# Node groups redistributed over the stages of a graph kernel, and attention weights kept short

**Profile.** One profiled execution on the slowest core, in us unless ns is written; L12 is line 12 of the kernel. 1 busy time (PEld: TensorE's weight loads), 2 busy tenths in 40 slices (PEclk: granted clock), 3 DMA queues, 4 the chain that ended last, 5 costly groups with the idle time before them and its releaser, 6 DMA issues. The chain is left out here.

```text
span 3454.5 us, 54326 instructions
## 1 busy us (share of the span) xinstructions
PE 2369.7 (69%) x13252; PEld 1790.1 (52%) x13252; DVE 2364.8 (68%) x7373; ACT 2039.4 (59%) x6253; POOL 2127.0 (62%) x2026
## 2 busy tenths in 40 slices
PE   7867774799947677773877777666566667786430
PEld 4523332466625556552766566544366657776330
DVE  7779991444459878995766677799644469978441
ACT  5724343677712189995877777699744458874110
POOL 7747772677330076645775777577577677701776
PEclk9989997899969988886988888787678889987555
DMA  6745555777539945544877788789787699943221
GB/s 183 226 128 162 163 161 120 236 248 246 178 92 318 279 147 172 176 157 132 244 222 223 248 269 270 228 280 279 224 221 221 176 264 274 254 129 100 82 89 41
DMA packets 521817, 678.87 MB, mean 197 GB/s; under 512 B 98911, under 2 KB 285670, under 8 KB 521505
## 3 DMA queue, kind: packets, MB, share of 16 engines
q1 hardware_dynamic: 455202, 549.18, 51.3%
q0 software_dynamic: 65856, 125.82, 13.8%
q10 hardware_dynamic: 446, 0.40, 0.0%
HBM read 398.69 MB, written 280.39 MB: 197 GB/s over the span
## 5 line engine op out<-in xcount | busy, mean ns | idle before, releaser
L1511 POOL DMA_INDIRECT xg<-r_d,src_row x392 | 429.0, 1095 | 166.9 <-issue 115.8
L1511 POOL DMA_INDIRECT xg<-x_d,src_any x392 | 415.6, 1060 | 150.2 <-issue 116.2
L266 POOL DMA_INDIRECT look<-table_d,ids x196 | 200.8, 1024 | 317.7 <-DVEq L1799 207.7
L2900 POOL DMA_INDIRECT out<-x_f,out_row x196 | 202.6, 1034 | 176.4 <-DVE x_f L2966 117.6
L1137 POOL DMA_INDIRECT xd<-in_x,ids x196 | 218.5, 1115 | 69.2 <-issue 51.8
L1511 POOL DMA_INDIRECT xg<-g_d,src_any x196 | 200.2, 1021 | 76.5 <-issue 51.5
L727 POOL DMA_INDIRECT rows_d<-row,slot_i x196 | 194.1, 990 | 69.4 <-issue 56.0
L2626 ACT ACTIVATE term_c<-term_c,inv_deg 128x128 f32<-128x128 f32 x392 | 124.9, 392 | 130.5 <-DVE term_c L2642 130.5
L2274 ACT ACTIVATE term_c<-xg,scale 128x128 f32<-128x128 f32 x392 | 125.3, 395 | 129.1 <-DMA xg<-r_d,src_row 68.5
L2240 PE MATMUL m_ps_c<-w_L_gnn_Wr,term_t_c 128*128 128x128 f32 x784 | 125.0, 309 | 107.3 <-ACT m_c L2265 107.1
L2186 DVE TENSOR_TENSOR_SCAN agg_t_c<-flags_c,agg_t_c,t_ps_c 128x512 f32<-128x512 bf16 x144 | 183.4, 1273 | 1.0 <-PE t_ps_c L2568 1.0
(11 more groups left out here) (510 smaller groups left out, 8368.6 us busy)
## 6 DMA issues: line engine op xcount, KB each, us to landing
flags_c<-cont_d SPq DMA_DIRECT2D x245, 128.0 KB, 4.9
xm<-rows_d SPq DMA_DIRECT2D x49, 512.0 KB
m_d<-m_c SPq DMA_DIRECT2D x98, 256.0 KB, 4.2
r_d<-r_c SPq DMA_DIRECT2D x98, 256.0 KB
m_in_c<-m_d SPq DMA_DIRECT2D x98, 256.0 KB
x_c<-x_d SPq DMA_DIRECT2D x98, 256.0 KB, 4.0
e_c<-rows_d SPq DMA_DIRECT2D x98, 256.0 KB
g_d<-g_f SPq DMA_DIRECT2D x50, 258.0 KB, 5.0
```

The costliest lines, as they stand in the source:

```text
L266: pool.indirect_dma_start(out=look[:, t, :], out_offset=None, in_=table_d[:, :], in_offset=bass.IndirectOffsetOnAxis(ap=ids[:, 0, t:t + 1] ...
L1511: pool.indirect_dma_start(out=xg[:, n % SC, k, 0:width], out_offset=None, in_=table, in_offset=bass.IndirectOffsetOnAxis(ap=rows[:, t:t + ...
L2900: pool.indirect_dma_start(out=out[:, :], out_offset=bass.IndirectOffsetOnAxis(ap=out_row[:, t:t + 1], axis=0), in_=x4[:, n % SF, k, :], in ...
```

**Starting point.**

| what | before |
|---|---|
| timed median of 3 | 3459.02 us |
| the profiled execution's own time | 3456.55 us |
| its span | 3454.5 us |
| PE busy | 2369.7 us (69%) |
| DVE busy | 2364.8 us (68%) |
| ACT busy | 2039.4 us (59%) |
| POOL busy | 2127.0 us (62%) |
| moved by DMA | 678.87 MB, mean 197 GB/s |

**Task.**

```python
# network 0: attention over edges, softmax by segment of dst, two heads of 64 values
alpha = einsum('ehc,ehc->eh', q, k) / sqrt(C)
ea = exp(alpha - segment_max(alpha, dst)[dst])
attn = ea / (segment_sum(ea, dst)[dst] + 1e-16)
out = segment_sum((v + e) * attn[:, :, None], dst)      # then + x @ W_skip, then a norm: x1
# network 1: three convolutions; between networks: x2 = norm(x1 + ...)
# network 2: two layers of
z = leaky((h[src] + e) @ W1.T summed over dst / deg + where(iso, h @ W3.T, h @ W2.T))
# u = x2 + network 2 ; network 3 needs u . w_attn for the logits; out = norm(...)
```

**Change tried.**

- Attention weights of the first softmax are split into three bf16 parts that sum to the f32 value and kept as six rows. The aggregation loads six rows per group, and PE spreads them over the 128 partitions with a product with a 0/1 matrix; DVE reads that product from PSUM. Before, each group loaded an f32 copy into all 128 partitions.
- In the aggregation the sum of squares is accumulated by four ACT instructions of 128 columns, in place of one of 512 columns and a DVE reduction.
- The dense block treats 34 groups in place of 48. The 14 groups that leave it have `x1` made in the first softmax block, the norm to `x2` in passes 1 and 2 (one per six steps), and the rest in pass 4 (one per two steps).
- In the dense block the product with `w_attn`, a POOL multiply and a DVE reduction before, is four fused DVE instructions.
- 32 look-ups go to the end of the edge block, 32 stay in the softmax block, and 132 (before 164) are in the dense block.

```diff
-        attn_d = dram("attn_d", [2, SLOTS])
+        attn_d = dram("attn_d", [6, SLOTS], BF16)
...
-        LOOKED = 32
+        LOOKED_E, LOOKED = 32, 64
...
+        LATE = 14
...
-        COUNTED = 36
+        COUNTED, FLAGGED, AHEAD_X = 36, 50, LATE + FILLED
...
+                    for t in range(LOOKED_E):
+                        look_up(pool, t)
+                    pool.wait_ge(looked.sem, looked.at(LOOKED_E))
...
+                    for t in range(LOOKED_E, LOOKED):
...
+                    for j in range(FLAGGED, FLAGGED + FX):
+                        early_load(sp, j)
+                    for j in range(FLAGGED, AHEAD_X):
+                        if j + FX < AHEAD_X:
+                            early_load(sp, j + FX)
+                        early_store(sp, j)
+                    for s in range(FO):
+                        sp.wait_ge(p_out[s].sem, p_out[s].at(len(range(s, AHEAD_X, FO))))
...
-                    carry_pe(pe, o_ps[0], most, 2, LONG - 1, 0, 0)
-                    carry_pe(pe, o_ps[1], seen, 2, 0, 1, 2)
-                    carry_pe(pe, o_ps[2], most, 3, LONG - 1, 0, 4)
-                    carry_pe(pe, o_ps[3], seen, 3, 0, 1, 6)
+                    early(0, 3)
+                    carry_pe(pe, o_ps, most, 2, LONG - 1, 0, 0)
+                    early(3, 6)
+                    carry_pe(pe, o_ps, seen, 2, 0, 1, 2)
+                    early(6, 8)
+                    carry_pe(pe, o_ps, most, 3, LONG - 1, 0, 4)
+                    early(8, 11)
+                    carry_pe(pe, o_ps, seen, 3, 0, 1, 6)
...
+                    for q in range(FLAGGED, AHEAD_X + 3):
+                        if q == FLAGGED + 6:
+                            act.wait_ge(weighed.sem, weighed.at(1))
+                            act.activation(given_l[:, 0:2, :], given_l[:, 0:2, :], ACT.Exp).then_inc(turned.sem, 1)
+                        early_act(act, q, FLAGGED, AHEAD_X, nx_ps, early_ps)
...
-                    climb(dve, most, given_l, 2, o_ps[0], 1)
-                    hand_back(dve, seen, most, 2, o_ps[1], 3)
+                    climb(dve, most, given_l, 2, o_ps, 1)
+                    for j in range(FLAGGED, FLAGGED + 2):
+                        early_dve(dve, j)
+                    hand_back(dve, seen, most, 2, o_ps, 3)
+                    for j in range(FLAGGED + 2, FLAGGED + 4):
+                        early_dve(dve, j)
                     dve.tensor_tensor(given_l[:, 0:2, :], given_l[:, 0:2, :], seen[:, 0:2, :], ALU.subtract).then_inc(weighed.sem, 1)
                     dve.wait_ge(turned.sem, turned.at(1))
-                    add_up(dve, most, given_l, 3, o_ps[2], 5)
-                    hand_back(dve, seen, most, 3, o_ps[3], 7)
+                    add_up(dve, most, given_l, 3, o_ps, 5)
+                    for j in range(FLAGGED + 4, FLAGGED + 7):
+                        early_dve(dve, j)
...
+                        dve.tensor_copy(share[:, j, :, :], seen[:, 0:2, :]).then_inc(steps_v.one(), 1)
+                        settled(dve)
+                        if j < 2:
+                            dve.tensor_tensor(seen[:, 0:2, :], seen[:, 0:2, :], share[:, j, :, :], ALU.subtract).then_inc(steps_v.one(), 1)
+                            settled(dve)
                     dve.sem_inc(results.sem, 1)
+                    for j in range(FLAGGED + 7, FLAGGED + 10):
+                        early_dve(dve, j)
...
-                            for v in range(2):
-                                sp.dma_start(attn_b[v * 64:(v + 1) * 64, s, :], attn_d[v, n * G:(n + 1) * G].partition_broadcast(64)).then_inc(g_in[s].sem, 16)
+                            sp.dma_start(attn_6[:, s, :], attn_d[:, n * G:(n + 1) * G]).then_inc(g_in[s].sem, 16)
...
+                    def spread_shares(n):
+
+                        pe.wait_ge(g_in[n % SG].sem, g_in[n % SG].at(4 * (n // SG + 1)))
+                        if n >= 2:
+                            pe.wait_ge(weighted.sem, weighted.at(n - 1))
+                        pe.matmul(w_ps[n % 2][:, :], heads[0:6, :, :].rearrange("p a c -> p (a c)"), attn_6[:, n % SG, :], start=True, stop=True).then_inc(spread_out.sem, 1)
...
-                            act.activation(flat(sq[:, n % 2, :, :]), y_ps[n % 3][:, :], ACT.Square).then_inc(squared.sem, 1)
+                            for k in range(K):
+                                made = act.activation(sq[:, n % 2, k, :], y_ps[n % 3][:, chunk(k)], ACT.Square, accum_out=sums[:, n % 2, k:k + 1])
+                            made.then_inc(squared.sem, 1)
...
-                            dve.tensor_tensor(v_in[:, s, :], v_in[:, s, :], attn_b[:, s, :], ALU.mult).then_inc(weighted.sem, 1)
+                            dve.wait_ge(g_in[s].sem, g_in[s].at(4 * (n // SG + 1)))
+                            dve.wait_ge(spread_out.sem, spread_out.at(n + 1))
+                            dve.tensor_tensor(v_in[:, s, :], w_ps[n % 2][:, :], v_in[:, s, :], ALU.mult).then_inc(weighted.sem, 1)
...
-                            dve.tensor_reduce(ss[:, n % 2, :], sq[:, n % 2, :, :], AX.X, ALU.add).then_inc(steps_v.one(), 1)
-                            settled(dve)
-                            dve.tensor_scalar(ss[:, n % 2, :], ss[:, n % 2, :], 1.0 / D, EPS, ALU.mult, ALU.add).then_inc(spread_ready.sem, 1)
+                            dve.tensor_scalar(ss[:, n % 2, :], sums[:, n % 2, :], 1.0 / D, EPS, ALU.mult, ALU.add).then_inc(spread_ready.sem, 1)
...
-        NG = -(-N // G) - FILLED
+        assert FILLED <= (2 * STEPS_H + STEPS_T - 18) // 3 + 1 and 2 * (LATE - 1) + 16 <= STEPS_E and 6 * LATE + 6 <= 2 * STEPS_H
+        NG = -(-N // G) - AHEAD_X
...
-                    dve.tensor_reduce(dotk[:, g % 2, :], dotw[:, g % 2, :, :], AX.X, ALU.add).then_inc(attended_sum.sem, 1)
+                    for k in range(K):
+                        made = dve.tensor_tensor_reduce(out=dotw[:, g % 2, k, :], in0=u[:, g % 3, k, :], in1=a0[:, k, :], scale=1.0, scalar=0.0,
+                                                        op0=ALU.mult, op1=ALU.add, accum_out=dotk[:, g % 2, k:k + 1])
...
-                    pool.tensor_tensor(dotw[:, g % 2, :, :], u[:, g % 3, :, :], a0[:, :, :], ALU.mult).then_inc(attended.sem, 1)
...
+            def half_of(T, phase):
+
+                m, late = divmod(T - phase - 3, 6)
+                return m if late == 0 and 0 <= m < LATE else -1
...
+                m = half_of(T, -3)
+                if m >= 0:
+                    if m >= 1:
+                        sp.wait_ge(h_y2.sem, h_y2.at(m))
+                    sp.dma_start(x_h[:, :, :], node_rows(x1_d, SLOTS + m * G)).then_inc(hx_in.sem, 16)
+                m = half_of(T, 6)
+                if m >= 0:
+                    sp.wait_ge(h_x2.sem, h_x2.at(m + 1))
...
+                m = half_of(T, 2)
+                if m >= 0:
+                    act.wait_ge(h_y2.sem, h_y2.at(m + 1))
+                    if m >= 1:
+                        act.wait_ge(hx_out.sem, hx_out.at(m))
+                    for k in range(K):
+                        made = act.activation(x2_h[:, k, :], y2_h[:, k, :], ACT.Square, accum_out=ss_h[:, k:k + 1])
+                    made.then_inc(h_squared.sem, 1)
+                m = half_of(T, 3)
+                if m >= 0:
+                    act.wait_ge(h_squared.sem, h_squared.at(m + 1))
+                    act.activation(root_h[:, :], ss_h[:, :], ACT.Sqrt, bias=eps_all[:, 0:1], scale=1.0 / D).then_inc(h_rooted.sem, 1)
+                m = half_of(T, 5)
+                if m >= 0:
+                    act.wait_ge(h_inv.sem, h_inv.at(m + 1))
+                    for k in range(K):
+                        made = act.activation(x2_h[:, k, :], y2_h[:, k, :], ACT.Copy, scale=inv_h[:, k:k + 1])
+                    made.then_inc(h_x2.sem, 1)
...
+                m = half_of(T, 1)
+                if m >= 0:
+                    dve.wait_ge(hx_in.sem, hx_in.at(m + 1))
+                    if m >= 1:
+                        dve.wait_ge(h_x2.sem, h_x2.at(m))
+                    dve.tensor_tensor(y2_h[:, :, :], x_h[:, :, :], b3_mid[:, :, :], ALU.add).then_inc(h_y2.sem, 1)
+                m = half_of(T, 4)
+                if m >= 0:
+                    dve.wait_ge(h_rooted.sem, h_rooted.at(m + 1))
+                    dve.reciprocal(inv_h[:, :], root_h[:, :]).then_inc(h_inv.sem, 1)
...
+                        def late_of(T, phase):
+
+                            j, odd = divmod(T - phase, 2)
+                            return j if odd == 0 and 0 <= j < LATE else -1
...
+                                sp.dma_start(x_l[:, j % 7, :, :], node_rows(x2_d, SLOTS + j * G)).then_inc(lx_in[j % 7].sem, 16)
+                            j = late_of(T, 15)
+                            if j >= 0:
+                                sp.wait_ge(l_g1_rows.sem, l_g1_rows.at(j + 1))
+                                sp.wait_ge(l_logit.sem, l_logit.at(j + 1))
```

(73 more changed lines are left out.)

201 lines of the change are left out of this document (157 added, 44 removed).

**Effect.** The kernel now needs 3.2% less time.

The changed kernel takes 3351.25 us (median of 8 runs, 3334.78 to 3357.95) against 3459.25 us (median of 8, 3451.77 to 3463.64): a ratio of 0.9684, 95% interval 0.9665 to 0.9704, or 108 us less.

What follows compares the result with a forecast made beforehand. ACT and DVE were taken to bound the dense block, DMA with DVE the aggregation, and gathers passes 1, 2 and 4. Terms -98 - 38 + 20 + 12 + 20 + 1 gave about -83 us: 3376 us, 8 in 10 between 3335 and 3425.

Steps and rivals of the forecast that it cites:

- Dense block, forecast -98: Dense block: fourteen groups fewer at some 7.7 us each save 108 us, 10 us come back, net about -98 us.
- fused dot products on DVE would cost 10 us: Dense block: four fused instructions per remaining group add 0.5 to 0.8 us to DVE, making it the limit near 8 us.
- Aggregation, forecast -38: Aggregation: less DMA volume and no DVE reduction take 49 groups from 4.0 to about 3.2 us each, -38 us.
- both limits fall together: Aggregation: DMA engines full and DVE right behind; both drop to about 3.2 us a group, with room on PE and ACT.
- Passes 1, 2 and 4, forecast +32: Gather passes: moved groups' work costs +12 us in passes 1 and 2 and +20 us in pass 4.
- the one that made DVE the limit of pass 4: Pass 4: 6 us of DVE work per two steps, atop 2.7 us a step, makes DVE just the limit: +20 us.
- charged 12 us with no row behind it: Passes 1 and 2: 14 small norms added where gathers already pace them, +12 us.
- First softmax, forecast +20: First softmax: 14 first norms, about 60 us of ACT work in a 65 us block, plus split and stores: +20 us.
- the overlap: First softmax: norms woven into the chain of short steps use mostly idle ACT, so about 60 us of work adds +20.
- Look-ups, forecast 0 to +3: End of the edge block: 32 look-ups fit behind its gathers, 0 to +3 us.

**Why the prediction held, and where its terms were off.**

The forecast was 3376 us, 83 us less than before, within 3335 to 3425; the kernel takes 3351.25 us, 108 us less (ratio 0.9684). Two terms were right, two large ones were wrong in opposite directions, and one was missing. That the sum came within 25 us is in part luck: 24.5 us too little for the first softmax stand against 32 us charged to passes where nothing was paid.

**The main cause is that 14 of 48 node groups left a block that takes 7.6 us per group, and were paid for at 3.2 us.** The dense block went from 401.4 to 296.6 us, 104.8 us less. The stages that took the groups over grew by 44.5 us in the first softmax and by nothing clear of the spread in passes 1, 2 and 4. That is about 60 of the 118 us between the two traced executions; the aggregation gives 39 and the start of pass 1 gives 14. A kernel that moves 7 groups instead of 14 confirms it: its dense block is 54.3 us longer, its softmax 24.5 us shorter, its passes 1 to 4 are not shorter (1125.7 us against 1119.7), and it takes 3377.93 us (ratio 0.9764), 28 us over the changed kernel.

**Dense block, forecast -98, measured -104.8.** The saving of 7.7 us a group was right. The whole block was put at 385 us and took 401.4, which does not touch the difference. The step that failed is that fused dot products on DVE would cost 10 us by making DVE the limit, at 8 us a group. The step is 7.71 us after (254.4 us for 33 steps) against 7.60 before, and ACT is still the busier engine (47.0 of 50 us, DVE 44.3 to 44.5). Four fused products were priced at their durations, 0.28 us each and a read-out. But a later one starts before the earlier one has ended; DVE in order of time in the kernel after:

```profile
1474.39 0.29 DVE L1814 CUSTOM_DVE_ANT_0 dotw_n<-u_n,a 128x128 f32<-128x128 f32 x1
1474.61 0.08 DVE L1814 DVE_READ_ACCUMULATOR2_ANT dotk_n<- 128x1 f32 x1
1474.61 0.28 DVE L1814 CUSTOM_DVE_ANT_0 dotw_n<-u_n,a 128x128 f32<-128x128 f32 x1
...
1475.24 0.16 DVE L1817 SCALAR_TENSOR_TENSOR shift_4n<-moments_n,inv_n 128x4 f32<-128x4 f32 x1
```

The four take 0.85 us from the first start (1474.39) to the next instruction (1475.24), not 4 x (0.29 + 0.08) = 1.48. The Trainium skill, page "VectorE: DVE Perf Modes", section "The DRAIN you can't avoid", states that the pipeline empties between two operations but that "A next op that is not held starts earlier"; by that, what an instruction adds is the distance between starts, and this trace agrees, with 0.21 to 0.22 us between the starts of instructions that last 0.28 to 0.29. The reduction that they replace has to be priced the same way; in the kernel before:

```profile
1602.36 0.69 DVE L1753 TENSOR_REDUCE dotk_n<-dotw_n 128x4 f32<-128x512 f32 x1
1602.96 0.15 DVE L1754 SCALAR_TENSOR_TENSOR shift_4n<-moments_n,inv_n 128x4 f32<-128x4 f32 x1
```

It took 0.60 us, so DVE got 0.25 us a group more, a third to a half of the 0.5 to 0.8 forecast, and stayed below ACT. With the product back on POOL the block took 299.6 us, no less than 296.6; but POOL's multiply held up some DVE instructions there, and the five kernels with the very same dense block differ by 9 us (290.5 to 299.7), so a cost of a few us is neither shown nor excluded.

**Aggregation, forecast -38, measured -38.9.** It was said that the DMA engines were full (share 1.06) with DVE right behind, and that both limits fall together, from 4.0 to 3.2 us a group. (From first to last scan a group took 3.8 us before and 3.0 after: both levels were set too high, their difference was right.) That is what the runs show. With the f32 weights loaded into all partitions again, and DVE still relieved of its reduction, the stage takes 185.9 us, with DVE at 34 to 36 of 50 us and DMA at 1.06. With short weights but the reduction back on DVE it takes 176.8 us, with DVE at 47 of 50 us and DMA at 0.81. With both it takes 144.4 us, where 183.3 were needed before. The reduction alone brings nothing, the short weights alone 6.5 us; together they bring 39.

**Passes 1, 2 and 4, forecast +32, measured nothing.** Summed with pass 3 they took 1121.1 us before and 1119.7 after. The step that failed is the one that made DVE the limit of pass 4: 2.7 us of its own in each step and 6 us for one moved node group in every two steps, 11.4 us where two steps take 10.8. (By these numbers alone 14 groups would have cost some 8 us, not the 20 charged.) The trace shows DVE at 43.6 and 45.8 of 50 us while POOL goes on issuing gathers at 38.4 us busy in 50, exactly as before the change. The durations of many short DVE instructions (norm statistics, fused products) had again been added where their starts count: in the 100 us from 2450 to 2550, with nine to ten moved groups, the DVE instructions of these groups last 59.3 us if durations are added, but DVE is busy for 89.4 us in all, of which its own part of the pass takes 49.9. So a moved group took about 4.2 us of DVE's time, not 6, and DVE stayed below the limit. In passes 1 and 2 POOL issued nearly without a break before the change (39 us busy in 50, as in pass 4), while ACT was busy for 37 to 42 and DVE for 31 to 38 of 50 us, and the small norms put nothing on POOL. The forecast said itself that gathers pace these passes, and then charged 12 us with no row behind it.

**First softmax, forecast +20, measured +44.5.** The work was put at 60 us, 4 to 5 us of ACT for each norm, of which 40 would hide under the chain. The work was sized too high: run one behind the other the norms took 2.9 us each with ACT busy throughout, 41 us for 14. The step that failed is the overlap, for none of it was hidden. With the 14 norms left out, plain copies in their place, the stage takes 58.5 us, as before, so the bf16 split and its six stores cost nothing that can be seen and the norms are the whole cost. They are woven into a chain that passes between DVE and PE four times. Each small product on PE that carries a value along the chain stands behind norms which wait for ACT, which waits for a reciprocal on DVE, which waits for the carry product: such waits of DVE grew from 1.0 to 1.3 us to 4.8 to 7.2 us. The chain grew from 38.7 to 68.6 us, and the norms that were left over ran after it. With the chain first and all norms behind it (and the weights stored before the rows), the chain takes 42.2 us, the norms 2.9 us each, the stage 94.9 us, and the kernel 3341.28 us (ratio 0.967, the same as the changed kernel within the intervals). So the weave gave no overlap that was worth anything.

**Missing: 14 us at the start of pass 1.** From the last dense row to the first scan of pass 1 it took 31.0 us before and 16.8 after. POOL issues gathers of pass 1 ahead inside the dense block, and its multiplies for the last node groups stood between them and waited for DVE, so the gathers ran to 17 us past the last row and held the barrier. With the multiplies put back on POOL that stretch takes 28.8 us; in the five other variants, which have none, 16.5 to 17.0. The total of that run (3359.8 us, ratio 0.972, against 0.9684) is 12 us higher, but the intervals overlap: the stretch is shown, the effect on the total is not separated from noise.

**Look-ups, forecast 0 to +3.** The edge block, which took over 32 of them, was no longer than before (958.8 against 961.7 us).

In sum: -104.8 - 38.9 - 14.2 + 44.5, and -4.5 in the rest, the edge block and the passes, make the -117.9 of the profiled executions. The median of the runs says -108. The changed kernel spreads over 23 us from run to run, and the profiled one lay near the low end; which stage holds that spread is open, since only one execution is traced. The changes of up to 5 us in single passes are within what the variants show among themselves (pass 2: 303.9 to 309.9 us), and nothing is read from them.

**What to carry to other kernels.**

Moving work out of a block that is full is worth its whole step time there; what it costs elsewhere depends on whether the receiving stage is paced by a queue that the work doesn't touch (POOL's issue of gathers here: free up to 46 of 50 us on DVE) or by a chain of short waits across engines (here: no overlap at all, because in-order queues make the chain wait for the filler's own waits). When two resources are both near full, relieve both or expect little: the halves alone were worth 0 and 6.5 us, both together 39. And price short instructions in a row by the distance between their starts, and look at the end of a block for an in-order engine whose small duties hold back what it issues ahead for the next.

**What the hardware showed that was not expected.**

- DMA share and POOL's pace are nearly independent in pass 4: with the share up from 0.85 to 0.96 POOL still issued a gather each 1.3 us (38.4 us busy in 50).
- The norms made ACT switch its function table inside the softmax chain. ACT of the kernel after, in order of time:

```profile
992.20 1.28 ACT L1383 ACT_TABLE_LOAD   x1
993.49 0.63 ACT L1383 ACTIVATE given_l<-given_l 98x512 f32<-98x512 f32 x1
994.14 1.28 ACT L331 ACT_TABLE_LOAD   x1
995.43 0.30 ACT L331 ACTIVATE root_p<-ss_p,eps_all 128x4 f32<-128x4 f32 x1
```

Each load takes 1.28 us and the next instruction starts 0.01 us after it. The Trainium skill, page "ScalarE: Activation LUTs", section "What ACT_TABLE_LOAD costs", gives about 1.28 us for the load, which the trace agrees with, and about 1.38 us more for emptying the engine's pipeline, which it does not show here: 0.02 us lie between the exponential's end (994.12) and the second load.
- DVE instructions last longer while POOL multiplies. In the kernel with the product with `w_attn` put back on POOL:

```profile
1360.73 1.27 POOL L1902 TENSOR_TENSOR dotw_n<-u_n,a 128x512 f32<-128x512 f32 x1
1361.16 0.87 DVE L1816 SCALAR_TENSOR_TENSOR shift_4n<-moments_n,inv_n 128x4 f32<-128x4 f32 x1
```

The DVE instruction, 0.15 us long in the median, ends 0.03 us after POOL's multiply. From 1270 to 1460 us, eleven DVE instructions were longer than usual by more than 0.25 us, the longest lasted 2.53 us, and each of them overlaps a multiply of POOL; in the kernel before, which has the same pair, there was none from 1270 to 1560 us and one of 1.78 us at 1599.47, so whether they meet depends on how the two engines fall together.
- The dense block of 34 groups took 290.5 to 299.7 us in the five kernels where it is the same, word for word (299.6 with the product on POOL), so a difference under some 9 us in this traced stage is not a finding.
